# One over the standard deviation of x, spread to all partitions by way of DRAM, with every fourth token in a tile

## The chip, the cores and the metric

The kernel runs on one NeuronCore of a Trainium2 chip. The metric is the device time of one execution in microseconds (us). TensorE is called PE here, VectorE DVE, ScalarE ACT, GpSimd POOL, and SyncE SP; SP only issues DMAs in this kernel. All arithmetic is in float32.

## What is computed

x has 16 images of 128 channels and 128 x 128 tokens. Phase 1 is linear attention on the channel-normalised x, with a projection, a second normalisation and a residual:

```python
xh  = (x - mean_c(x)) / sqrt(var_c(x) + 1e-6)          # over the 128 channels of a token
q, k, v = split(w_qkv @ xh)                             # 4 heads of 32
q = softmax(q, over the 32 of a head) * 32**-0.5
k = softmax(k, over all tokens of an image)
context = k @ v.T / n                                   # per head
out = w_out @ (context.T @ q) + b_out
x1  = x + (out - mean_c) * rsqrt(var_c + 1e-5) * g
```

Phase 2 runs a recurrence over 2048 tokens of each of 64 rows, `y = sigmoid(bn(W @ ln(x1)) + V @ y)`, and adds y to x1. The change touches phase 1 alone.

## The kernel before

**Tiling.** Phase 1 works on chunks of 512 tokens, each [128 channels x 512], 32 chunks per image and 512 in all. Each chunk is cut into TL = 4 tiles of 128 tokens, tile t being tokens 128t to 128t + 127. The means over channels are taken out of the weights at the start, so that only the factor 1/std of each token is still needed.

**Steps.** Every engine runs one loop of steps, written out by hand as `step(S)`. In step s an engine works on several chunks at once: `S.has(lag)` guards the work on chunk s - lag, and `S.upto(lag)` is the count that a semaphore has when that chunk's work is done. Lags 0 to 4 belong to the attention pass of an image; lags A2 = 39 and up (`A2 + 1`, `A2 + 2` ...) belong to the second pass, on an image whose context matrix is complete. So both passes run together from step 39 to step 517; the last image's second pass ends in a `tail`. Each engine takes the operations of its step strictly in the order in which they are written, and waits on semaphores of the others. No planner stands behind that order. On PE alone a weight load (PEld) runs beside the matmul before it.

**The first normalisation, step by step.** SP loads chunk s + 4 (line 590, `load_a1`, line 560, xin with four buffers). PE transposes chunk s into bank 1, tokens on partitions (lag 0, line 655, four transposes). DVE takes statistics of each token (lines 1048 and 1079, into mv). POOL adds the epsilon and takes the power -0.5 (lines 960 and 964, rstd, the last operations of POOL's step). ACT copies the transposed chunk out of PSUM (line 838, xTs). One step later POOL multiplies it by rstd, with the factor per partition (line 949, xhT, lag 1), and PE transposes that back to channels on partitions (line 732, lag 1, the last group of PE's step). One more step later ACT copies it out of PSUM (line 814, xh, lag 2, the first operation of ACT's step), and PE multiplies by the k weights (line 691, bank k_b) and by the q weights (line 701, bank q_b).

**The rest of the attention pass.** DVE takes the maximum of k (line 1103), the maximum of q (line 1108), updates the running maximum (line 1116) and subtracts (line 1120). ACT takes exp of k (line 858, ek) and of q (line 825). PE transposes ek (line 685, lag 3), ACT copies it (line 843, ekT), and PE adds ekT times [xhT, 1] to G (line 677, lag 4); the column of ones, written once at the start, gives the sum of k's softmax. DVE sums q (line 1133), POOL divides (line 928, qhT), PE transposes it (line 708) and ACT copies it into q_image (line 864).

**The second pass.** PE takes o = M q (line 664), ACT squares it (line 822), DVE sums (line 1071), POOL takes 1/std (lines 938 and 942), ACT multiplies (line 850, onT), PE transposes back (line 671), DVE adds the residual (line 1065, x1o) and SP stores it (`store_x1`). PE transposes x1o (line 715, lag A2 + 2), DVE takes its statistics (lines 1127 and 1141, smv), and one step later POOL takes 1/std of those (lines 918 and 923, srstd), which are the first operations of POOL's step. ACT multiplies (line 832, thT) and PE adds the Gram matrix (line 724).

**Order on POOL** in a step: 918, 923 (srstd), 928 (qhT), 938, 942 (orstd), 949 (xhT), 953 (a copy), 960, 964 (rstd). **Order on PE**: 655, 664, 671, 677, 685, 691, 701, 708, 715, 724, 732. **Order on DVE**: 1048, 1065, 1071, 1079, 1098, 1103, 1108, 1116, 1120, 1127, 1133, 1141, 1147. **Order on SP**: load_a1, load_q, store_x1, load_x2, each behind a wait, all on one DMA queue.

At the very start SP also loads the weights; line 553 spreads the 128 values of `b_out` to all partitions (`b_out.partition_broadcast(C)`, b_rows).

## Time and profile before

| | |
|---|---|
| median of 3 runs | 4873.88 us (4871.43 to 4877.39) |
| the profiled execution: its own time, its span | 4873.73 us, 4871.9 us |
| share of the span busy: PE, DVE, ACT, POOL | 96%, 87%, 80%, 78% |
| instructions | 147190 |
| DMA | 822 MB, mean 169 GB/s |

The page's 40 slices are 122 us each; phase 1 fills the first 30, phase 2 the last 10. Busy times are per engine and overlap each other, so their sum means nothing; what counts is which engine, or which chain of waits from engine to engine, comes round slowest in a step. In the timeline a row gives the start, the time until the end of the last of its xN instructions, the engine, the line, the tile written and the tiles read, and in brackets how long the engine had been idle and who released it.

### The profile page before, as it was taken

The page shows a single profiled execution, that of the slowest core. Times are in us where ns is not written, and L with a number is a line of the kernel's source. Part 1 is how long each engine was busy: PE and PEld are TensorE (multiplying, and loading weights), DVE is VectorE, ACT ScalarE, POOL GpSimd, SP SyncE. Part 2 cuts the span into 40 slices and gives each one's busy share as a digit, 9 for nine tenths or more (in the row PEclk, how much of TensorE's full clock was granted, in tenths as well). Part 3 has the DMA queues.
Part 4 walks back from the last instruction along what each step waited for, and adds up shares of the span by engine and source line. Part 5 has one row for each costly group of instructions (what it writes and reads, how often), then busy time and mean ns, then how long its engine had stood idle before and what let it go on. Part 6 is the DMA issues. An engine that isn't in the chain of part 4 may idle for free. (4 is left out here: it accounts for less than half of the span.)

```text
span 4871.9 us, 147190 instructions
## 1 busy us (share of the span) xinstructions
PE 4689.2 (96%) x38254; PEld 4401.2 (90%) x38254; DVE 4238.5 (87%) x13980; ACT 3898.1 (80%) x10332; POOL 3782.9 (78%) x5129
## 2 busy tenths in 40 slices
PE   7899999999999999999999999999988899999996
PEld 6799999999999999999999999999977899999996
DVE  7899999999999999999999999999976788888884
ACT  5688888888888888888888888888867677777774
POOL 5688888888888888888888888888866377777775
PEclk9999999999999999999999999999999899999998
DMA  2255555555555555555555555555548499999999
GB/s 59 87 150 151 150 145 145 149 146 149 145 149 145 148 146 147 146 147 146 147 147 147 147 147 147 147 148 150 150 117 245 147 271 274 274 274 267 267 270 217
DMA packets 1849192, 822.43 MB, mean 169 GB/s; under 512 B 1251680, under 2 KB 1776864, under 8 KB 1844576
## 3 DMA queue, kind: packets, MB, share of 16 engines
q1 hardware_dynamic: 1844704, 818.82, 63.4%
q14 instruction: 215, 1.76, 0.1%
q10 hardware_dynamic: 4224, 1.05, 0.1%
q8 instruction: 49, 0.80, 0.1%
HBM read 415.96 MB, written 269.48 MB: 141 GB/s over the span
## 5 line engine op out<-in xcount | busy, mean ns | idle before, releaser
L531 POOL TENSOR_TENSOR x_t<-x_t,y 128x512 f32<-128x512 f32 x512 | 777.6, 1544 | 292.8 <-ACT y L447 292.8
L447 ACT ACTIVATE y<-bank,zbias 128x128 f32<-128x128 f32 x2112 | 775.5, 367 | 258.2 <-PE bank L424 75.6
L424 PE MATMUL bank<-y,VT 128*128 128x128 f32 x4216 | 878.4, 290 | 0.8 <-ACT y L447 0.7
L406 PE MATMUL bank<-th_t,WzT 128*128 128x128 f32 x4224 | 822.4, 277 | 41.5 <-DVE th_t L482 41.1
L701 PEld LDWEIGHTS bank<-WqT,xh 128*128 128x128 f32 x4096 | 538.4, 192 | 245.3 <-issue 245.3
L482 DVE TENSOR_TENSOR th_t<-x_t,bank 128x512 f32<-128x512 f32 x528 | 545.8, 1034 | 169.6 <-PE bank L406 119.1
L406 PEld LDWEIGHTS bank<-th_t,WzT 128*128 128x128 f32 x4224 | 645.4, 194 | 45.9 <-issue 26.7
L850 ACT ACTIVATE onT<-bank,orstd 128x128 f32<-128x128 f32 x1920 | 547.3, 368 | 137.9 <-POOL orstd L942 137.4
L424 PEld LDWEIGHTS bank<-y,VT 128*128 128x128 f32 x4216 | 629.5, 188 | 9.8 <-ACT y L447 2.2
L832 ACT ACTIVATE thT<-bank,srstd 128x128 f32<-128x128 f32 x1920 | 547.3, 368 | 81.0 <-POOL srstd L923 51.5
L964 POOL TENSOR_TENSOR rstd<-veps,minus_half 128x4 f32<-128x4 f32 x512 | 530.8, 1037 | 76.4 <-POOL veps L960 1.9
L928 POOL TENSOR_TENSOR qhT<-qs,q_inv 128x512 f32<-128x512 f32 x512 | 536.7, 1048 | 62.3 <-DVE q_inv L1147 62.2
L923 POOL TENSOR_TENSOR srstd<-veps,minus_half 128x4 f32<-128x4 f32 x480 | 497.7, 1037 | 83.5 <-POOL veps L918 83.3
L677 PE MATMUL bank<-xhT,ekT 128*128 128x129 f32 x4096 | 541.5, 274 | 0.0
L701 PE MATMUL bank<-WqT,xh 128*128 128x128 f32 x4096 | 540.2, 275 | 0.0
L942 POOL TENSOR_TENSOR orstd<-veps,minus_half 128x4 f32<-128x4 f32 x480 | 483.2, 1007 | 71.1 <-POOL veps L938 3.1
L949 POOL TENSOR_TENSOR xhT<-xTs,rstd 128x512 f32<-128x512 f32 x512 | 532.4, 1040 | 0.2
L691 PE MATMUL bank<-xh,WkT 128*128 128x512 f32 x1024 | 525.2, 595 | 0.0
L822 ACT ACTIVATE sq<-bank 128x512 f32<-128x512 f32 x480 | 286.6, 597 | 285.9 <-PE bank L664 285.9
L724 PE MATMUL bank<-thT 128*128 128x129 f32 x3840 | 510.6, 275 | 2.9 <-ACT thT L832 2.2
L664 PE MATMUL bank<-MT,qin 128*128 128x128 f32 x3840 | 507.6, 275 | 3.6 <-ACT onT L850 3.6
L677 PEld LDWEIGHTS bank<-xhT,ekT 128*128 128x128 f32 x4096 | 497.7, 191 | 0.0
(147 smaller groups left out, 11446.5 us busy)
## 6 DMA issues: line engine op xcount, KB each, us to landing
x_t<-x_scratch SPq DMA_DIRECT2D x34, 4096.0 KB, 15.1
xin<-in_x SPq DMA_DIRECT2D x512, 256.0 KB, 2.9
qin<-q_image SPq DMA_DIRECT2D x512, 256.0 KB, 2.7
x2in<-in_x SPq DMA_DIRECT2D x512, 256.0 KB, 2.9
out<-x_t SPq DMA_DIRECT2D x248, 512.0 KB, 7.6
x_scratch<-x1o SPq DMA_DIRECT2D x768, 128.0 KB, 2.1
x_scratch<-x1o SPq DMA_DIRECT2D x512, 64.0 KB, 1.8
r_t<-r_scratch SPq DMA_DIRECT2D x68, 64.0 KB, 2.0
```

Source lines behind the costliest of these rows:

```text
L406: i = pe.matmul(z_b[c][g % 2][:, u * CC:(u + 1) * CC], WzT[:], th_t[c][:, g % 2, u, :], start=(u == 0), stop=False, skip_group_check=True)
L424: pe.matmul(z_b[c][g % 2][:, u * CC:(u + 1) * CC], VT[:], last, start=False, stop=(u == GS - 1), skip_group_check=True).then_inc(pre_ps[c], 1)
L447: act.activation(y[c][:, g % RING, u, :], z_b[c][g % 2][:, u * CC:(u + 1) * CC], ACT.Sigmoid, bias=zbias[:]).then_inc(y_sb[c], 1)
L482: dve.tensor_tensor(th_t[c][:, g % 2], x1_t[c][tile][:, :, h * GS:(h + 1) * GS].rearrange("p q u -> p u q"), r_b[c][g % 2][:].rearrange("p ...
L531: pool.tensor_tensor(dst, dst, y[c][:, g % RING, :, :].rearrange("p u q -> p q u"), ALU.add).then_inc(slot_free[c], 1)
L677: i = pe.matmul(G, ekT[:, S.slot(4, 2), tile(t)], xhT[:, S.slot(4, 4), t, :], start=False, stop=False, skip_group_check=True)
L701: i = pe.matmul(q_b[:, tile(t)], xh[:, S.slot(2, 2), tile(t)], WqT[:], start=True, stop=True)
L832: i = act.activation(thT[:, p, t, 0:C], x1T_b[:, t * C:(t + 1) * C], ACT.Copy, scale=srstd[:, p, t:t + 1])
L850: i = act.activation(onT[:, p, t * C:(t + 1) * C], o_b[:, t * C:(t + 1) * C], ACT.Copy, scale=orstd[:, p, t:t + 1])
L928: pool.tensor_tensor(qhT[:, S.slot(4, 2), :].rearrange("q (h d) -> q h d", d=DH), qs[:, S.slot(4, 4), :].rearrange("q (h d) -> q h d", d=D ...
L949: pool.tensor_tensor(xhT[:, S.slot(1, 4), :, 0:C], xTs[:, p, :].rearrange("n (t c) -> n t c", c=C), rstd[:, p, :].unsqueeze(2).to_broadcas ...
L964: pool.tensor_tensor(rstd[:, p, :], veps[:, 0, :], minus_half[:], ALU.pow).then_inc(x_rstd, 1)
```

## The change

The factor 1/std is no longer put on the transposed chunk. POOL's rstd [128 partitions x 4] of a chunk is written to a row of 512 values in DRAM, and read back from there to all 128 partitions (`rows`), so that POOL can multiply xin itself (channels on partitions) by the row. The transposes of xin and of ek now take tokens t, t + 4, t + 8 ... as tile t, so that the four values of a partition are neighbours in the row. G is formed from the unscaled xTs, with rstd put on ekT by ACT (four activations with a scale instead of one copy), and the column of ones becomes the column of std, which DVE writes as the reciprocal of rstd.

PE's four transposes of line 732 and ACT's copy of line 814 are gone. POOL's multiplication moves from behind orstd (lag 1) to between srstd and qhT (lag 2), with waits for xin, for the row and for the q matmul of two steps before. SP's step begins with the row's write, then load_a1 (for chunk s + 2, behind the multiplication of chunk s - 2), load_q, the row's read, and then the stores and loads of before.

```diff
--- before.py
+++ after.py
@@ -77,6 +77,9 @@
+    row_s = nc.dram_tensor("row_scratch", (2, CH), F32).ap()
...
@@ -173,10 +178,11 @@
         xin = sa("xin", [C, 4, CH])
         bn6 = sa("bn6", [C, TL, 6])
         mv = sa("mv", [C, 2, TL, 2])
-        rstd = sa("rstd", [C, 2, TL])
+        rstd = sa("rstd", [C, 4, TL])
+        rows = sa("rows", [C, 2, CH])
         w_mean = sa("w_mean", [C, 3])
-        xTs = sa("xTs", [C, 2, CH])
-        xhT = sa("xhT", [C, 4, TL, C + 1])
+
+        xTs = sa("xTs", [C, 4, TL, C + 1])
         xh = sa("xh", [C, 2, CH])
         nmax = sa("nmax", [C, 2])
         ncmax = sa("ncmax", [C, 1])
@@ -211,7 +217,7 @@
-        kx_b, oq_b = bank[6], bank[7]
+        ekT_b, oq_b = bank[6], bank[7]
@@ -585,9 +591,21 @@
             def image(b, steps, halves):
                 for s in range(steps):
                     S = Step(b, s)
-                    if S.has(-4):
-                        sp.wait_ge(xT_ps, S.upto(0))
-                        load_a1(*of(b, s + 4))
+                    if S.has(1):
+
+                        row = row_s[S.slot(1, 2)]
+                        sp.wait_ge(x_rstd, S.upto(1))
+                        settle(sp)
+                        if S.has(3):
+                            sp.wait_ge(xh_sb, S.upto(3))
+                            settle(sp)
+                        sp.dma_start(row.rearrange("(p t) -> p t", t=TL), rstd[:, S.slot(1, 4), :]).then_inc(
+                            row_st[S.slot(1, 2)], 16)
+                    if S.has(-2):
+                        if S.has(2):
+                            sp.wait_ge(xh_sb, S.upto(2))
+                            settle(sp)
+                        load_a1(*of(b, s + 2))
                     if S.has(A2 - 4):
                         sp.wait_ge(qh_sb, S.upto(A2 - 4))
                         settle(sp)
@@ -595,13 +613,17 @@
                             sp.wait_ge(o_ps, S.upto(A2))
                         settle(sp)
                         load_q(of(b, s - A2 + 4)[1])
+                    if S.has(1):
+                        sp.wait_ge(row_st[S.slot(1, 2)], 16 * S.in_slot(1, 2))
+                        settle(sp)
+                        sp.dma_start(rows[:, S.slot(1, 2), :], row.partition_broadcast(C)).then_inc(row_in[S.slot(1, 2)], 16)
                     if S.has(A2 + 1):
                         sp.wait_ge(x1_sb, S.upto(A2 + 1))
                         store_x1(halves[s >= D + 1], *of(b, s - A2 - 1))
                     if S.has(A2 - 3):
                         load_x2(*of(b, s - A2 + 3))
 
-            for i in range(4):
+            for i in range(2):
                 load_a1(0, i)
             image(0, NC, (0, 0))
             image(1, NC, (0, 0))
@@ -652,7 +674,7 @@
                     if S.has(1):
                         pe.wait_ge(xT_sb, S.upto(1))
                     for t in range(TL):
-                        i = pe.transpose(xT_b[:, tile(t)], xin[:, S.slot(0, 4), tile(t)], ident[:])
+                        i = pe.transpose(xT_b[:, tile(t)], xin[:, S.slot(0, 4), t::TL], ident[:])
                     i.then_inc(xT_ps, 1)
                 if S.has(A2):
                     pe.wait_ge(q_in[S.slot(A2, 4)], 16 * S.in_slot(A2, 4))
@@ -672,17 +694,18 @@
                     i.then_inc(on_ps, 1)
                 if S.has(4):
                     pe.wait_ge(g_res, S.upto(4))
+                    pe.wait_ge(x_std, S.upto(4))
                     pe.wait_ge(ekT_sb, S.upto(4))
                     for t in range(TL):
-                        i = pe.matmul(G, ekT[:, S.slot(4, 2), tile(t)], xhT[:, S.slot(4, 4), t, :], start=False, stop=False,
+                        i = pe.matmul(G, ekT[:, S.slot(4, 2), tile(t)], xTs[:, S.slot(4, 4), t, :], start=False, stop=False,
                                       skip_group_check=True)
                     i.then_inc(g_ps, 1)
                 if S.has(3):
                     pe.wait_ge(ek_sb, S.upto(3))
-                    if S.has(2):
-                        pe.wait_ge(xh_sb, S.upto(2))
-                    for t in range(TL):
-                        i = pe.transpose(kx_b[:, tile(t)], ek[:, S.slot(3, 2), tile(t)], ident[:])
+                    if S.has(4):
+                        pe.wait_ge(ekT_sb, S.upto(4))
+                    for t in range(TL):
+                        i = pe.transpose(ekT_b[:, tile(t)], ek[:, S.slot(3, 2), t::TL], ident[:])
                     i.then_inc(ekT_ps, 1)
                 if S.has(2):
                     pe.wait_ge(xh_sb, S.upto(2))
@@ -702,6 +725,8 @@
                     i.then_inc(q_ps, 1)
                 if S.has(4):
                     pe.wait_ge(q_nrm, S.upto(4))
+                    if S.has(5):
+                        pe.wait_ge(qh_sb, S.upto(5))
                     if S.has(A2 + 1):
                         pe.wait_ge(x1_sb, S.upto(A2 + 1))
                     for t in range(TL):
@@ -724,13 +749,6 @@
                         i = pe.matmul(gram, thT[:, S.slot(A2 + 4, 2), t, 0:C], thT[:, S.slot(A2 + 4, 2), t, :], start=False, stop=False,
                                       skip_group_check=True)
                     i.then_inc(gram_ps, 1)
-                if S.has(1):
-                    pe.wait_ge(ln, S.upto(1))
-                    if S.has(3):
-                        pe.wait_ge(ekT_sb, S.upto(3))
-                    for t in range(TL):
-                        i = pe.transpose(kx_b[:, tile(t)], xhT[:, S.slot(1, 4), t, 0:C], ident[:])
-                    i.then_inc(xh_ps, 1)
                 if S.at(3) or S.at(4) or S.at(5):
                     if S.has(2):
                         pe.wait_ge(q_sub, S.upto(2))
@@ -807,11 +825,6 @@
                 act.copy(d, bank[2][:, i * C:(i + 1) * C]).then_inc(wT_sb, 1)
 
             def step(S):
-                if S.has(2):
-                    act.wait_ge(xh_ps, S.upto(2))
-                    if S.has(4):
-                        act.wait_ge(q_ps, S.upto(4))
-                    act.copy(xh[:, S.slot(2, 2), :], kx_b[:]).then_inc(xh_sb, 1)
                 if S.at(4):
                     act.wait_ge(gT_ps, S.b)
                     act.copy(GT[:], q_b[:, 0:C]).then_inc(gT_sb, 1)
@@ -833,14 +846,18 @@
                     i.then_inc(thT_sb, 1)
                 if S.has(0):
                     act.wait_ge(x_bn, S.upto(0))
-                    if S.has(2):
-                        act.wait_ge(ln, S.upto(2))
-                    act.copy(xTs[:, S.slot(0, 2), :], xT_b[:]).then_inc(xT_sb, 1)
+                    if S.has(4):
+                        act.wait_ge(g_ps, S.upto(4))
+                    act.copy(xTs[:, S.slot(0, 4), :, 0:C], xT_b[:].rearrange("n (t c) -> n t c", c=C)).then_inc(xT_sb, 1)
                 if S.has(3):
                     act.wait_ge(ekT_ps, S.upto(3))
                     if S.has(5):
                         act.wait_ge(g_ps, S.upto(5))
-                    act.copy(ekT[:, S.slot(3, 2), :], kx_b[:]).then_inc(ekT_sb, 1)
+                    act.wait_ge(x_rstd, S.upto(3))
+                    for t in range(TL):
+                        i = act.activation(ekT[:, S.slot(3, 2), t * C:(t + 1) * C], ekT_b[:, t * C:(t + 1) * C], ACT.Copy,
+                                           scale=rstd[:, S.slot(3, 4), t:t + 1])
+                    i.then_inc(ekT_sb, 1)
                 if S.has(A2):
                     p = S.slot(A2, 2)
                     act.wait_ge(o_rstd, S.upto(A2))
@@ -921,6 +938,12 @@
                         pool.wait_ge(s_kept, S.upto(A2 + 5))
                     pool.wait_ge(s_var, S.upto(A2 + 3))
                     pool.tensor_tensor(srstd[:, p, :], veps[:, 2, :], minus_half[:], ALU.pow).then_inc(s_rstd, 1)
+                if S.has(2):
+                    pool.wait_ge(x_in[S.slot(2, 4)], 16 * S.in_slot(2, 4))
+                    if S.has(4):
+                        pool.wait_ge(q_ps, S.upto(4))
+                    pool.wait_ge(row_in[S.slot(2, 2)], 16 * S.in_slot(2, 2))
+                    pool.tensor_tensor(xh[:, S.slot(2, 2), :], xin[:, S.slot(2, 4), :], rows[:, S.slot(2, 2), :], ALU.mult).then_inc(xh_sb, 1)
                 if S.has(4):
                     pool.wait_ge(q_rec, S.upto(4))
                     if S.has(6):
@@ -940,14 +963,6 @@
                         pool.wait_ge(o_nrm, S.upto(A2 + 2))
                     pool.wait_ge(o_var, S.upto(A2))
                     pool.tensor_tensor(orstd[:, p, :], veps[:, 1, :], minus_half[:], ALU.pow).then_inc(o_rstd, 1)
-                if S.has(1):
-                    p = S.slot(1, 2)
-                    pool.wait_ge(x_rstd, S.upto(1))
-                    pool.wait_ge(xT_sb, S.upto(1))
-                    if S.has(5):
-                        pool.wait_ge(g_ps, S.upto(5))
-                    pool.tensor_tensor(xhT[:, S.slot(1, 4), :, 0:C], xTs[:, p, :].rearrange("n (t c) -> n t c", c=C),
-                                       rstd[:, p, :].unsqueeze(2).to_broadcast([C, TL, C]), ALU.mult).then_inc(ln, 1)
                 if S.has(A2 + 3):
                     pool.wait_ge(s_rstd, S.upto(A2 + 3))
                     pool.tensor_copy(r_all[:, bass.ds((S.upto(A2 + 3) - 1) * TL, TL)], srstd[:, S.slot(A2 + 3, 2), :]).then_inc(s_kept, 1)
@@ -958,10 +973,10 @@
                         pool.wait_ge(x_rstd, S.upto(1))
                     settle(pool)
                     pool.tensor_scalar(veps[:, 0, :], mv[:, p, :, 1], 1e-6, None, ALU.add).then_inc(x_var, 1)
-                    if S.has(2):
-                        pool.wait_ge(ln, S.upto(2))
+                    if S.has(4):
+                        pool.wait_ge(ekT_sb, S.upto(4))
                     pool.wait_ge(x_var, S.upto(0))
-                    pool.tensor_tensor(rstd[:, p, :], veps[:, 0, :], minus_half[:], ALU.pow).then_inc(x_rstd, 1)
+                    pool.tensor_tensor(rstd[:, S.slot(0, 4), :], veps[:, 0, :], minus_half[:], ALU.pow).then_inc(x_rstd, 1)
 
             def tail(S):
                 if S.has(4):
...
@@ -1086,6 +1099,11 @@
                     dve.reciprocal(small[:, 5:6], G[:, C:C + 1]).then_inc(img_rz, 1)
                     dve.wait_ge(img_rz, S.b)
                     dve.tensor_scalar(Gs[:], G[:, 0:C], small[:, 5:6], DH ** -0.5 / N, ALU.mult, ALU.mult).then_inc(gs_sb, 1)
+                if S.has(1):
+                    dve.wait_ge(x_rstd, S.upto(1))
+                    if S.has(5):
+                        dve.wait_ge(g_ps, S.upto(5))
+                    dve.reciprocal(xTs[:, S.slot(1, 4), :, C], rstd[:, S.slot(1, 4), :]).then_inc(x_std, 1)
                 if S.has(3):
                     dve.wait_ge(al_sb, S.upto(3))
                     if S.has(4):
```

## Rows read from the trace of the kernel before

**Rows 1.** The page, part 1: busy us, share of the span, instructions by engine.
```profile
PE 4689.2 (96%) x38254; PEld 4401.2 (90%) x38254; DVE 4238.5 (87%) x13980; ACT 3898.1 (80%) x10332; POOL 3782.9 (78%) x5129
```
**Rows 2.** Stretches: us, busy (instructions) of PE, PEld, DVE, ACT, POOL, PEclk, DMA share, GB/s.
```profile
20.00:240.00 220.00, 193.09 (x1416) 165.38 (x1415) 183.28 (x636) 141.33 (x301) 139.71 (x172) 1.00 0.24 71
...
2000.00:3000.00 1000.00, 992.34 (x8142) 923.12 (x8141) 918.54 (x3524) 851.84 (x2246) 820.91 (x1259) 1.00 0.55 147
```
**Rows 3.** Timeline of one step of both passes.
```profile
2002.84 1.14 ACT L832 ACTIVATE thT<-bank,srstd 128x128 f32<-128x128 f32 x4
...
2003.14 1.02 PE L691 MATMUL bank<-xh,WkT 128*128 128x512 f32 x2
...
2004.32 0.62 ACT L843 COPY ekT<-bank 128x512 f32<-128x512 f32 x1
...
2005.10 0.69 DVE L1108 TENSOR_REDUCE q_mx<-bank 128x16 f32<-128x512 f32 x1 [0.20 <-PE bank L701]
...
2006.66 0.60 PE L732 MATMUL bank<-ident,xhT 128*128 128x128 f32 x4
...
2006.99 0.47 PEld L655 LDWEIGHTS bank<-ident,xin 128*128 128x128 f32 x4
2007.10 0.60 PE L655 MATMUL bank<-ident,xin 128*128 128x128 f32 x4
...
2007.34 0.62 ACT L814 COPY xh<-bank 128x512 f32<-128x512 f32 x1
...
2007.81 0.37 DVE L1141 BATCH_NORM_AGGREGATE smv<-s 128x2 f32<-128x6 f32 x4
...
2008.41 0.23 POOL L918 TENSOR_SCALAR veps<-smv 128x4 f32<-128x4 f32 x1 [0.70 <-DVE smv L1141]
...
2008.81 1.04 POOL L923 TENSOR_TENSOR srstd<-veps,minus_half 128x4 f32<-128x4 f32 x1 [0.17 <-POOL veps L918]
...
2009.82 1.05 POOL L928 TENSOR_TENSOR qhT<-qs,q_inv 128x512 f32<-128x512 f32 x1
...
2010.20 1.02 PE L691 MATMUL bank<-xh,WkT 128*128 128x512 f32 x2
```
**Rows 4.** Instructions of lines 918 and 949: ns min/median/max, first and last start.
```profile
L918 POOL TENSOR_SCALAR veps<-smv x279: 227/228/230, 1005.4 to 2994.9; 128x4 f32<-128x4 f32 x140
L918 POOL TENSOR_SCALAR veps<-smv x480: 227/228/230, 237.4 to 3651.7; 128x4 f32<-128x4 f32 x160
L949 POOL TENSOR_TENSOR xhT<-xTs,rstd x512: 1037/1040/1045, 21.0 to 3594.9; 128x512 f32<-128x512 f32 x171
```
**Rows 5.** Waits, 1000 to 3000 us: who waited for whom, us, times, longest.
```profile
POOL veps L918 <- DVE smv L1141: 172.9, 279, 0.8
```
**Rows 6.** Groups by line, the page and 1000 to 3000 us: busy us, mean ns, idle before.
```profile
L531 POOL TENSOR_TENSOR x_t<-x_t,y 128x512 f32<-128x512 f32 x512 | 777.6, 1544 | 292.8 <-ACT y L447 292.8
...
L655 PEld LDWEIGHTS bank<-ident,xin 128*128 128x128 f32 x1116 | 130.5, 141 | 0.1
...
L1147 DVE RECIPROCAL q_inv<-q_sum 128x16 f32<-128x16 f32 x279 | 61.4, 220 | 0.0
```
**Rows 7.** Timeline where POOL released PE, and SP issued without a wait.
```profile
2223.93 0.89 DVE L1048 BATCH_NORM_STATS2 bn<-bank 128x6 f32<-128x128 f32 x4 [3.46 <-issue]
...
2226.31 0.39 SPq L578 DMA_DIRECT2D x_scratch<-x1o  x1
...
2226.89 0.37 SPq L579 DMA_DIRECT2D x_scratch<-x1o  x1
...
2227.66 1.04 POOL L949 TENSOR_TENSOR xhT<-xTs,rstd 128x512 f32<-128x512 f32 x1
...
2228.76 0.66 PE L732 MATMUL bank<-ident,xhT 128*128 128x128 f32 x4 [0.88 <-POOL xhT L949]
```
**Rows 8.** DMA issues, start and 1000 to 3000 us: count, KB each, us to landing.
```profile
W_in<-in_L_ffn_W SPq DMA_DIRECT2D x1, 64.0 KB, 2.1
...
b_rows<-in_L_conv_b_out SPq DMA_DIRECT2D x1, 64.0 KB, 5.4
...
x2in<-in_x SPq DMA_DIRECT2D x280, 256.0 KB, 2.8
xin<-in_x SPq DMA_DIRECT2D x279, 256.0 KB, 2.9
qin<-q_image SPq DMA_DIRECT2D x279, 256.0 KB, 2.7
```

More of the change, by code:

```diff
@@ L108, in build @@
         x_in = [sem(f"x_in{i}") for i in range(4)]
-        xT_ps, x_bn, xT_sb, x_mv, x_var, x_rstd, ln = (
-            sem(s) for s in ("xT_ps", "x_bn", "xT_sb", "x_mv", "x_var", "x_rstd", "ln"))
-        xh_ps, xh_sb, k_ps, kc_max, k_max, al_sb, ek_sb, ekT_ps, ekT_sb, g_res, g_ps = (
-            sem(s) for s in ("xh_ps", "xh_sb", "k_ps", "kc_max", "k_max", "al_sb", "ek_sb", "ekT_ps", "ekT_sb", "g_res", "g_ps"))
+        xT_ps, x_bn, xT_sb, x_mv, x_var, x_rstd, x_std = (
+            sem(s) for s in ("xT_ps", "x_bn", "xT_sb", "x_mv", "x_var", "x_rstd", "x_std"))
+        row_st = [sem(f"row_st{i}") for i in range(2)]
+        row_in = [sem(f"row_in{i}") for i in range(2)]
+        xh_sb, k_ps, kc_max, k_max, al_sb, ek_sb, ekT_ps, ekT_sb, g_res, g_ps = (
+            sem(s) for s in ("xh_sb", "k_ps", "kc_max", "k_max", "al_sb", "ek_sb", "ekT_ps", "ekT_sb", "g_res", "g_ps"))
         q_ps, q_max, q_sub, q_exp, q_tot, q_rec, q_nrm, qh_ps, qh_sb = (
@@ L1014, in _ @@
             chain(dve.memset(thT[:, :, :, C:C + 1], 1.0))
-            for i in range(4):
-                chain(dve.memset(xhT[:, i, :, C:C + 1], 1.0))
             dve.wait_ge(w_in, 8 * 16)
```

## The prediction

> **What bounds the kernel now.** I read the page first, then the stretches, then the timeline of one step, then the waits. The page [rows 1] shows PE busy for 96% of the span, DVE for 87%, ACT and POOL for about 80%; that is an average over two phases, so it only says where to look. The stretches [rows 2] narrow it: from 2000 to 3000 us, where both passes run together, PE is busy for 99%, at a granted clock of 1.00, DVE for 92%, ACT for 85%, POOL for 82%. The chain that ended last on the page covers only the end of the program and says nothing of this phase. In the timeline [rows 3] PE's k matmul (line 691) starts at 2003.14 and again at 2010.20, and the groups between stand end to end: a step is PE's own work, 7.06 us. Over 278 steps it is (2994.9 - 1005.4) / 278 = 7.156 us [rows 4]. By the busy shares DVE works 6.57 us of that, ACT 6.10, POOL 5.87.
>
> The view that decides is the one that looks harmless. POOL's step begins with line 918, which waits for DVE's smv, in 279 of 279 steps, 0.6 us each [rows 5]. Idle time on POOL costs nothing as long as nobody waits for what comes behind it. So POOL is not free to run ahead: its step is pinned to the end of DVE's step, and DVE's step to PE's q matmul (line 1108 waited for line 701, [rows 3]).
>
> **What it removes.** PE's four transposes of line 732: from 2006.66 to the next group at 2007.10, 0.44 us a step [rows 3]. That alone would take PE to 7.05 - 0.44 = 6.61 us. On ACT the copy of xh (0.62) goes, and the copy ekT (0.62) becomes four scaled pieces; four such pieces of line 832 take 1.14 [rows 3]. ACT: 1.14 - 0.62 - 0.62 = -0.10 us a step, nothing on a path, since ACT waits in each step. The memsets of ones at the start are nothing.
>
> **What it adds on DVE and POOL.** A reciprocal of 128 x 4 on DVE: at most the 0.22 us of the 128 x 16 one [rows 6], not below zero. It waits for x_rstd (POOL's last work of the step before) and for the G matmul of the step before, both long done, and stands ahead of line 1098, where DVE will have slack (below): nothing. POOL's product xhT goes and the product xh comes; in this phase both POOL products of 128 x 512 take 1.04 to 1.05 us [rows 3, 4], phase 2's takes 1.54 [rows 6]. I take 1.04, since the new one is contiguous like these, and keep 1.54 for the range. POOL's sum doesn't change. Its place does.
>
> **The moved wait.** PE's k matmul of step s now waits for POOL's xh of the same step, which stands behind 918 and 923, which wait for DVE's smv from the step before, which stands behind the k and q matmuls of that step. That closes a loop of one step, from [rows 3]:
> - line 691 to line 1108 (the q matmul's end is in it): 2005.10 - 2003.14 = 1.96
> - line 1108 to the end of line 1141, with DVE busy throughout: 2008.18 - 2005.10 = 3.08
> - smv to line 918: 0.23
> - line 918 to line 923: 0.40
> - line 923 to POOL's next product: 1.01
> - the product xh: 1.04
> - its end to PE's matmul: 2228.76 - 2228.70 = 0.06, as where POOL released PE [rows 7].
>
> Sum 7.78 us, above PE's 6.61 and DVE's 6.57 + 0.22 = 6.8. PE then stands about 1.17 us ahead of line 691 in each step, and DVE about 1.0 ahead of line 1103. Once an image DVE stands for 3.46 us with no wait in the profile [rows 7]; it still shows, less the 1.0: 2.4 / 32 = 0.08 a step. So 7.86 us a step. Behind the waiting product on POOL stand qhT, orstd and rstd: orstd ends some 2.2 us after line 691 starts, onT (1.14) 3.4 after, and PE asks for it at line 664, four more groups on, at about 3.9. That holds. PE at 6.61 of 7.86 is 84% busy; in the first stretch it was 88% busy at clock 1.00 [rows 2], so I keep that clock.
>
> **The row's way.** SP gets two more DMAs a step and three waits. The write: 128 packets of 16 B, 2 KB; W_in, 32 times that, lands in 2.1 us [rows 8], and there are some 3 us between rstd and the next xh: hidden. The read: 256 KB, from one row of 2 KB to 128 partitions. It is issued behind load_a1, which waits for the xh before, and the next xh waits for it. That is a second loop: xh's end, two issues at 0.58 each ahead of it [rows 7], the landing L, and 1.04 for the product: 2.2 + L. Behind the read on SP stand the stores and x2in, which is loaded three steps ahead, and load_a1 now comes two steps ahead instead of four: at 2.8 and 2.9 us to landing [rows 8] neither is late. L is what the trace of before does not show. From below: transfers of 256 KB land in 2.7 to 2.9. From above: the one spread of a DRAM row to all partitions, b_rows, took 5.4 for 64 KB, against 2.1 for W_in of the same size and packet count [rows 8]. If that excess of 3.3 grows with the bytes, L = 2.1 + 4 x 3.3 = 15.3. I take 5.4, the nearest row in kind and with as many packets; the bytes are what I don't know. Then this loop is 7.6, just under the other.
>
> Against that price the Trainium skill, "DMA: Bandwidth & Descriptors", section "Anatomy of one DMA", has about 2 us plus the bytes at 436 GB/s, so about 2.6 us here, an estimate. W_in agrees with it (2.1), b_rows (5.4) does not. By it this loop would be 4.8 and the result of the phase with both passes the same.
>
> In the first 41 steps, from 21.0 to 237.4 us, 5.28 each [rows 4], line 918 has no work yet, and the row's loop sets the pace: 7.6.
>
> **The sum**, against the profiled execution's 4873.7 us (the median, 4873.9, is the same to 0.2):
> - filling: the first row's write and read, 2.1 + 5.4: +8
> - 41 steps x (7.6 - 5.28): +95
> - steps 42 to 513, 471 x (7.86 - 7.156): +332
> - the last image's second pass and phase 2: 0.
>
> 4873.7 + 435 = **5309 us**. With L at 2.7 the first steps cost nothing, about 5205; with the product at 1.54 about 5540.
>
> **Rivals.** *The row's read sets the step.* It decides from L = 5.7. With the excess doubled, L = 8.7 and 10.9 us a step: 8 + 41 x 5.6 + 471 x 3.74 = +2000, 6875 us. With all of it fourfold, 17.5 us a step, 10.3 ms. For it: b_rows. Against: that is one transfer, at the start, with cold queues around it, and its row lies in a smaller piece of DRAM than 2 KB, so the 2 KB may be spread better.
>
> *PE's strided loads.* The transposes of lines 655 and 685 now load every fourth element, 16 bytes apart; today a load takes 141 ns [rows 6], and four take 0.47 us [rows 3], so that they follow each other at (0.47 - 0.14) / 3 = 0.11. No row shows a strided one. Eight a step at twice that cost 0.88, hidden in PE's 1.17; at four times 2.64, and PE's step is 9.25: 471 x 2.09 + 95, about 5960 us. The Trainium skill, "SBUF — State Buffer", Door 1, has lines of 16 bytes, and a penalty for each access that goes to a new one; by that rule every element here would pay.
>
> *Faster.* If xh were there when PE comes to line 691, PE would need 6.61, DVE 6.8 would be next, and a step some 6.85: 471 x -0.31, about 4725 us. It is decided at line 918: smv would have to come 1.2 us earlier in the step than now. The waits [rows 5] speak against it, in every step.
>
> That the change doesn't do what it says I see no way to; rstd, the row and the product are needed for the output.
>
> **Chances.** The forecast 0.56; the row's read as the bound 0.26, about half of it beyond 7200; strided loads 0.06; faster 0.07; something between 0.05. The range goes from 5150 (a short L, and 0.1 us less in the loop) to 7200 (L at twice the excess, and some), and leaves out the faster case and the far half of the row's: 0.2. The forecast's own range is 5200 to 5540. Faster by over 0.2% has 0.07, within 0.2% (about what a measurement of this kernel can tell from no change) 0.01, slower 0.92.
>
> **What would show it.** Right: PE waits for POOL's xh at line 691 in every step, about 1.2 us; DVE waits for line 691 about 1.0; POOL waits for smv as before and no longer than before; the product takes 1.04; the read lands in less than 5.7 us; a step is 7.8 to 7.9. Wrong: POOL waits for the row's DMA ahead of the product in the stretch with both passes (the row's loop); weight loads of line 655 well above 141 ns; or PE without idle time, with DVE at its limit.

## The result, and the profile after

| | before | after |
|---|---|---|
| median | 4874.14 us | 5392.64 us (5386.51 to 5396.28, 4 runs) |
| ratio, 95% interval | | 1.1062 (1.1043 to 1.1081) |
| span of the profiled execution | 4871.9 us | 5384.7 us |

The change costs 518 us; 435 were forecast. Every engine now works for a smaller share of its time than in [rows 1, 2]. The page after, part 1, and the same two stretches (us, then busy time and instructions of PE, PEld, DVE, ACT, POOL, PEclk, DMA share, GB/s):

```profile
PE 4650.3 (86%) x36206; PEld 4267.3 (79%) x36206; DVE 4244.7 (79%) x14488; ACT 3945.1 (73%) x11356; POOL 3892.7 (72%) x5129
```
```profile
20.00:240.00 220.00, 168.45 (x1085) 140.73 (x1086) 163.57 (x599) 126.63 (x325) 129.76 (x149) 0.97 0.35 96
2000.00:3000.00 1000.00, 858.43 (x6633) 774.23 (x6632) 805.74 (x3211) 755.52 (x2207) 743.70 (x1101) 1.00 0.60 161
```

Where the time lies is read from POOL's first operation with work of the second pass (line 918 before, 935 after), which marks one step each time. After, over the whole program (ns min/median/max, first and last start):

```profile
L935 POOL TENSOR_SCALAR veps<-smv x480: 227/228/229, 264.2 to 4161.7; 128x4 f32<-128x4 f32 x160
```

Against [rows 4] the first of these starts at 264.2 instead of 237.4: the first stage costs 26.8 us. From the first to the last it is 3897.5 us instead of 3414.3: 479 steps of 8.137 instead of 7.128, 483.2 us. After the last, 2.8 us remain of the 512.8 by which the spans differ. So the loss is one us in every step of both passes.

The waits from 1000 to 3000 us show who waits in those steps, and the timeline shows one of them. Waits: who waited for whom, us in total, times, longest.

```profile
POOL veps L935 <- DVE smv L1159: 363.2, 245, 1.6
PEld bank L714 <- POOL xh L946: 324.5, 245, 1.5
DVE ncmax L1121 <- PE bank L714: 309.4, 238, 1.4
```

Timeline of one step after, from PE's k matmul to the next one (in brackets the idle time before and its releaser):

```profile
2003.93 1.12 PE L714 MATMUL bank<-xh,WkT 128*128 128x512 f32 x2 [1.12 <-POOL xh L946]
...
2005.09 0.69 DVE L1121 TENSOR_REDUCE ncmax<-bank 128x1 f32<-128x512 f32 x1 [1.40 <-PE bank L714]
...
2005.98 0.69 DVE L1126 TENSOR_REDUCE q_mx<-bank 128x16 f32<-128x512 f32 x1 [0.20 <-PE bank L724]
...
2008.70 0.37 DVE L1159 BATCH_NORM_AGGREGATE smv<-s 128x2 f32<-128x6 f32 x4
...
2009.35 0.23 POOL L935 TENSOR_SCALAR veps<-smv 128x4 f32<-128x4 f32 x1 [1.51 <-DVE smv L1159]
...
2009.75 1.04 POOL L940 TENSOR_TENSOR srstd<-veps,minus_half 128x4 f32<-128x4 f32 x1 [0.18 <-POOL veps L935]
...
2010.76 1.26 POOL L946 TENSOR_TENSOR xh<-xin,rows 128x512 f32<-128x512 f32 x1
...
2012.08 1.12 PE L714 MATMUL bank<-xh,WkT 128*128 128x512 f32 x2 [1.18 <-POOL xh L946]
```

PE waits for POOL, POOL for DVE, DVE for PE, each in all or nearly all of the 245 steps of the stretch. No engine is at its limit there; the wait goes round a ring. The row's DMA has no part in it: in the whole list of that stretch it stands with 1.6 us. It is in the first stage, where POOL waited for it 41 times, 86.1 us in all (page after, parts 5 and 6):

```profile
L946 POOL TENSOR_TENSOR xh<-xin,rows 128x512 f32<-128x512 f32 x512 | 646.8, 1263 | 86.1 <-DMA rows<-row_scratch 86.1
...
rows<-row_scratch SPq DMA_DIRECT2D x512, 256.0 KB, 4.1
```

### The profile page after: what moved, and what is told of

Read it like the earlier page. It is cut to its first block and busy times, and to the rows that moved or that the text cites. A ratio compares the mean times of both kernels' runs of the same rounds, so it can differ in the third digit from the quotient of the medians.

```text
span 5384.7 us, 147789 instructions
## 1 busy us (share of the span) xinstructions
PE 4650.3 (86%) x36206; PEld 4267.3 (79%) x36206; DVE 4244.7 (79%) x14488; ACT 3945.1 (73%) x11356; POOL 3892.7 (72%) x5129
## 5 line engine op out<-in xcount | busy, mean ns | idle before, releaser
L714 PE MATMUL bank<-xh,WkT 128*128 128x512 f32 x1024 | 579.1, 648 | 584.8 <-POOL xh L946 584.7
L1121 DVE TENSOR_REDUCE ncmax<-bank 128x1 f32<-128x512 f32 x512 | 354.0, 691 | 642.4 <-PE bank L714 642.1
L946 POOL TENSOR_TENSOR xh<-xin,rows 128x512 f32<-128x512 f32 x512 | 646.8, 1263 | 86.1 <-DMA rows<-row_scratch 86.1
L714 PEld LDWEIGHTS bank<-xh,WkT 128*128 128x128 f32 x1024 | 152.8, 188 | 682.2 <-POOL xh L946 682.2
L488 DVE TENSOR_TENSOR th_t<-x_t,bank 128x512 f32<-128x512 f32 x528 | 545.4, 1033 | 172.9 <-PE bank L412 116.9
L935 POOL TENSOR_SCALAR veps<-smv 128x4 f32<-128x4 f32 x480 | 109.3, 228 | 708.2 <-DVE smv L1159 708.2
L858 ACT ACTIVATE ekT<-bank,rstd 128x128 f32<-128x128 f32 x2048 | 602.2, 407 | 0.0
L700 PE MATMUL bank<-xTs,ekT 128*128 128x129 f32 x4096 | 541.7, 274 | 0.0
L965 POOL TENSOR_TENSOR orstd<-veps,minus_half 128x4 f32<-128x4 f32 x480 | 483.2, 1007 | 71.5 <-POOL veps L961 5.1
```

What stands on the lines that cost most here:

```text
L488: dve.tensor_tensor(th_t[c][:, g % 2], x1_t[c][tile][:, :, h * GS:(h + 1) * GS].rearrange("p q u -> p u q"), r_b[c][g % 2][:].rearrange("p ...
L714: pe.matmul(k_b[:], WkT[:], xh[:, S.slot(2, 2), :], start=True, stop=True).then_inc(k_ps, 1)
L858: i = act.activation(ekT[:, S.slot(3, 2), t * C:(t + 1) * C], ekT_b[:, t * C:(t + 1) * C], ACT.Copy, scale=rstd[:, S.slot(3, 4), t:t + 1])
L946: pool.tensor_tensor(xh[:, S.slot(2, 2), :], xin[:, S.slot(2, 4), :], rows[:, S.slot(2, 2), :], ALU.mult).then_inc(xh_sb, 1)
```

## The experiments

The theory: the product's place in POOL's step, behind the wait for DVE's smv, closes the ring and makes the step. The rivals: the row's DMAs, the product's own length, the strided weight loads. The diffs here are shortened: what stands in brackets or behind three dots stands for code that is left out.

**The product first in POOL's step**

```diff
 def step(S):   # POOL
+    if S.has(2):
+        (waits; xh = xin * rows)
     if S.has(A2 + 3):
         (veps, srstd)
-    if S.has(2):
-        (waits; xh = xin * rows)
```

> Only the place of the product on POOL changes: it becomes the first operation of POOL's step, ahead of the two operations that wait for smv. Theory (the loop smv, srstd, product, k matmul, q matmul, smv sets the step at 8.16 us): the loop is cut, PE no longer waits 1.3 us a step for the product, and the next bound is DVE's 6.57 + 0.15 us or PE's 6.7; a step of 6.8 to 7.1 us, in all 4700 to 4870 us. Rival 1 (the row's read sets the step): the read's place on SP is the same, so the time stays within 2% of 5392. Rival 2 (strided loads slow PE): PE's work is the same, the time stays at 5392.

Measured: 4875.86 us, ratio to before 1.0005 (0.9996 to 1.0015). The whole loss is gone, and with it all three waits of the ring from the top of the list (1000 to 3000 us):

```profile
ACT thT L845 <- POOL srstd L946: 234.6, 274, 2.0
PEld bank L724 <- issue: 135.3, 566, 0.2
POOL xh L934 <- DMA rows<-row_scratch: 85.8, 235, 1.2
```

That the place is the cause is shown. The list is now led by ACT's wait for srstd, which POOL does behind the product; it comes back at the end. The gain over before that was expected did not come. The steps, from line 941 here, tell why the sum is zero:

```profile
L941 POOL TENSOR_SCALAR veps<-smv x480: 219/230/240, 265.3 to 3649.3; 128x4 f32<-128x4 f32 x160
```

479 steps of 7.065 us win 30 us on the 7.128 of before, and the first stage, still 28 us longer, gives them back.

**The row's read ahead of SP's two loads** (in the changed kernel, POOL's order untouched)

```diff
         sp.dma_start(row..., rstd...)          # the row's write
+        (wait for its landing; rows <- row)
     load_a1, load_q
-    (wait for its landing; rows <- row)
```

> Only SP's order changes: the row's read goes ahead of load_a1 and load_q, so it is issued some 3 us earlier in a step and no longer waits for the product before. Theory: the row is there before POOL comes to it anyway, so the stretch with both passes stays at 8.16 us a step and the whole within 0.7% of 5392 (only the first 41 steps, where POOL waits 2.1 us each for the row, can gain, at most 60 us). Rival 1: the read leaves the loop, at least 1.2 us a step, 550 us less. Rival 2: no change.

Measured: 5370.41 us, 1.1017 (1.0995 to 1.1039). The step of both passes did not move, and the ring is there as before:

```profile
POOL veps L935 <- DVE smv L1159: 363.3, 245, 1.6
PEld bank L714 <- POOL xh L946: 319.7, 245, 1.5
```

The first stage ends 16.9 us earlier (line 935 first starts at 247.3 us). So the row's way costs some 17 us of the first stage and nothing of the rest.

**The product done twice**, the first time into a tile that nobody reads:

```diff
+    pool.tensor_tensor(xd, xin, rows, ALU.mult)
     pool.tensor_tensor(xh, xin, rows, ALU.mult)
```

> POOL does the product twice, the first time into a scratch tile that nobody reads. Theory: the product lies in the loop, so 1.26 us more in each of 471 to 512 steps, 590 to 645 us more: 5985 to 6040 us. A theory of throughput (POOL busy 6.1 of 8.16 us a step has room for 1.26 more) expects no change; strided loads as the cause expect no change either.

Measured: 6412.57 us in one run, 1020 more than the changed kernel, where some 600 were expected. The timeline holds a step of the expected length:

```profile
2000.20 0.23 POOL L936 TENSOR_SCALAR veps<-smv 128x4 f32<-128x4 f32 x1 [3.08 <-DVE smv L1163]
...
2001.62 1.26 POOL L949 TENSOR_TENSOR xd<-xin,rows 128x512 f32<-128x512 f32 x1
...
2009.57 0.23 POOL L936 TENSOR_SCALAR veps<-smv 128x4 f32<-128x4 f32 x1 [1.51 <-DVE smv L1163]
...
2020.42 0.23 POOL L936 TENSOR_SCALAR veps<-smv 128x4 f32<-128x4 f32 x1 [3.00 <-DVE smv L1163]
```

From 2000.20 to 2009.57 it is 9.37, the 8.15 of above and 1.22. The next one takes 10.85. The stretches say why (PEclk is the last number but two):

```profile
2030.00:2040.00 10.00, 7.66 (x63) 6.99 (x62) 7.18 (x29) 6.13 (x19) 7.30 (x10) 1.00 0.36 107
2040.00:2050.00 10.00, 7.72 (x48) 6.46 (x47) 5.51 (x25) 6.12 (x19) 7.29 (x10) 0.83 0.53 153
2050.00:2060.00 10.00, 7.60 (x62) 6.93 (x62) 7.28 (x30) 6.36 (x20) 7.30 (x10) 1.00 0.37 101
```

PE's granted clock falls to 0.83 in the middle one of these stretches: for a part of it PE runs at the lower of its two levels, 1.2 GHz instead of 2.4. Ahead of its k matmul PE had stood for 2.3 us (at 2004.15); in the changed kernel it stands for 1.1 us there and keeps 1.00. Since PE's own groups lie in the ring, each fall is paid for. So 1.22 us more on POOL is 1.22 us more a step, as the theory says; over 512 steps that is 625 us. The other 400 fit the clock: of the 479 steps of both passes, the 206 that hold no time at the lower level take 9.3 us at the median, the others 10.9 on average, and what all steps take above 9.3 adds up to some 410 us. No run took the two apart.

**Tiles of neighbours, as before the change**, so that the row is written in pieces of 4 bytes:

```diff
-    row.rearrange("(p t) -> p t", t=TL)
+    row.rearrange("(t p) -> p t", t=TL)
-    pe.transpose(..., xin[:, ..., t::TL], ident)    # and ek
+    pe.transpose(..., xin[:, ..., tile(t)], ident)
```

> Tiles of 128 neighbouring tokens as in the kernel before, so that PE's loads are contiguous again and the row is written 4 bytes at a time, 512 packets instead of 128 of 16 bytes. Theory: neither is in the loop; loads go back from 209 to 141 ns with no effect, the write takes longer but is needed only some 3 us later; within 0.7% of 5392. Rival 2 (strided loads): most of the 518 us comes back. Rival 1: slower by what the write adds.

Measured: 7676.12 us, 1.5747 (1.5715 to 1.5778). A miss of 2300 us. SP's waits, and the write and the read of one row in its timeline:

```profile
SPq L227 <- DMA row_scratch<-rstd: 813.3, 156, 8.2
```
```profile
2007.60 0.37 SPq L602 DMA_DIRECT2D row_scratch<-rstd  x1
...
2018.33 0.34 SPq L619 DMA_DIRECT2D rows<-row_scratch  x1
```

Between them lie 10.7 us, load_a1 and load_q among them. From 1000 to 3000 us SP stood for the write's landing twice in the changed kernel, 0.9 us in all; here 156 times, 5.2 us each. The same 2 KB in 512 pieces instead of 128 makes SP the bound, and the loads behind it late (ACT stands for 5.4 us behind load_q at 2020.23). The granted clock was 0.84 from 1000 to 2000 us; how much of the loss is the clock's was not taken apart. The next run keeps the write in 128 pieces and has none of this loss. So the every-fourth-token tiles are what makes this write bearable; they are not decoration.

**Contiguous weight loads without that write**

```diff
-    pe.transpose(..., xin[:, ..., t::TL], ident)    # and ek
+    pe.transpose(..., xin[:, ..., tile(t)], ident)
```

> The changed kernel with tiles of 128 neighbouring tokens on PE, and the row still written 16 bytes a partition. It leaves out that the factors fit their tokens: the row's values stand in another order than xin's tokens. Every instruction, size and wait is that of the changed kernel but for the step of PE's loads. Theory: PE has 1.3 us of idle time a step ahead of the k matmul, the loads go from 209 to 141 ns and nothing else changes: within 0.4% of 5392. Rival 2 (strided loads carry the loss): most of the 518 us comes back.

Measured: 5390.11 us, 1.1059 (1.1037 to 1.1082), the changed kernel's time. Its load, and that of the changed kernel, 1000 to 3000 us (busy us, mean ns):

```profile
L677 PEld LDWEIGHTS bank<-ident,xin 128*128 128x128 f32 x980 | 114.2, 141 | 0.3
```
```profile
L677 PEld LDWEIGHTS bank<-ident,xin 128*128 128x128 f32 x980 | 136.7, 206 | 0.3
```

A strided load takes 206 ns instead of 141, eight of them 0.5 us a step of PEld, which runs beside PE; what is left of that for PE is hidden in its wait.

**The product with four factors**

```diff
-    xin, rows, ALU.mult
+    xin as (t n), rows[:, 0:TL] repeated over n, ALU.mult
```

> The changed kernel, where POOL's product takes four values of the row, each repeated 128 times, in place of 512 of its own. It leaves out the other 508 factors. Theory: the product goes from 1.26 to the 1.04 us that the product of the kernel before took with such an operand, and lies in the loop: 471 x 0.22 = 104 us less, 5280 to 5295 us. If the second operand is not what made it 1.26, the time stays at 5392; if the product is not in the loop, the product is shorter and the time stays.

Measured: 5280.17 us, 1.0834 (1.0812 to 1.0856), as expected. The product's group:

```profile
L946 POOL TENSOR_TENSOR xh<-xin,rows 128x512 f32<-128x512 f32 x252 | 261.8, 1039 | 0.0
```

1.04 us instead of 1.26, and 112 us less: 512 x 0.22 = 113. The product's length lies in the ring one to one, and it is the second full operand that makes it long.

**Both: product first, and the read ahead of the two loads**

> Both moves together: the product first on POOL, and the row's read ahead of load_a1 and load_q on SP. In the run with the product first the step was 7.07 us, and POOL waited 0.36 us for the row in 235 of 283 steps, so there the row's loop (product, two loads issued, the read's issue, 4.1 to land, product) should be the bound. Theory: with the read first that loop goes too, the next bounds are DVE's 6.57 + 0.15 and PE's 6.7; a step of 6.8 to 6.95 us, 4740 to 4830 us in all. Rival (something on PE, ACT or DVE holds the step at 7.0, the row only just waits with it): 4840 to 4880.

Measured: 5183.65 us, 1.0639 (1.0622 to 1.0657). A miss: 350 us above the expected range. Two edits that lost nothing alone make a new wait together:

```profile
ACT q_image L881 <- DMA qin<-q_image: 276.3, 185, 2.4
...
PE bank L693 <- ACT q_image L881: 183.4, 183, 2.5
```

The timeline shows SP issue the write, wait for it, and only then go on:

```profile
2012.87 0.34 SPq L602 DMA_DIRECT2D row_scratch<-rstd  x1
...
2017.01 0.33 SPq L607 DMA_DIRECT2D rows<-row_scratch  x1
...
2018.23 0.47 SPq L572 DMA_DIRECT2D qin<-q_image  x1
...
2022.71 0.59 ACT L881 COPY q_image<-bank 128x512 f32 x1 [2.36 <-DMA qin<-q_image]
```

load_q comes 5.4 us behind the write. ACT's copy overwrites the piece of q_image that load_q reads, so it waits until that has landed, and PE waits for ACT. At the ring's 8.15 us a step there was room for SP to stand; at 7.0 there is none.

The same with **contiguous weight loads**, to see whether these cost something once the ring is open:

> As the run with both moves, with tiles of neighbouring tokens on PE (the factors do not fit their tokens, as above). Where PE is near the bound the strided loads should count: about 0.05 us for each of two groups of four, 0.1 us a step, 47 us less than with both moves alone if PE binds, nothing if DVE or another loop does.

Measured: 5188.93 us, 1.0647 (1.0625 to 1.0668), no less than with strided ones. But SP sets the step in both, so this says nothing of a version in which PE would.

**load_q into the gap, load_a1 behind the read** (product first)

```diff
     (the row's write)
-    load_a1
     load_q
     (wait for the landing; the row's read)
+    load_a1
```

> As the kernel with the product first on POOL, but SP's step runs: the row's write, load_q, the row's read, load_a1. load_q, whose lateness cost the version with the read directly behind the write, fills the time in which the write lands, and load_a1, which waits for the product before, is no longer ahead of the read. Theory (the loop product, load_a1, load_q, read, landing, product held the product-first kernel at 7.07 us a step): the step falls to PE's own groups, 6.75 to 6.9 us, 470 x 0.2 = 100 us less, and about 20 less in the first stage: 4730 to 4810 us; POOL no longer waits for the row in steps of both passes. Rival 1 (DVE was as good as full there, and the row only came late beside it): 4840 to 4880, step 7.0. Rival 2 (any read ahead of load_a1 makes a load late): over 5000, with PE waiting for q_image or for xin.

Measured: 4842.86 us, 0.9937 (0.9921 to 0.9954). Faster than both kernels, but by 0.6% where the theory had 1.3 to 3%: the time and the step are those of its first rival. What holds the step is not that rival's full DVE, though, as the next part shows.

```profile
L941 POOL TENSOR_SCALAR veps<-smv x480: 219/230/244, 245.0 to 3614.2; 128x4 f32<-128x4 f32 x160
```

The first stage gains 20 us on the product-first version, as expected; the step only falls from 7.065 to 7.034, 15 us where 100 were expected. POOL still waits for the row in 142 steps, 61.5 us in all, at most 1.3:

```profile
POOL xh L934 <- DMA rows<-row_scratch: 61.5, 142, 1.3
```

**The row's write 0.25 us earlier still**

```diff
-    r_all <- srstd              # POOL, ahead of rstd
     veps, rstd
+    r_all <- srstd
```

> As the last one, and on POOL the copy of srstd into r_all stands behind rstd instead of ahead of it, so that the row's write can go 0.25 us earlier. If what is left is the row's way (rstd, write, landing, read, landing, about one step long), 0.1 to 0.25 us a step, 50 to 120 us less than the last one; if POOL no longer waits for the row there, within 15 us of it.

Measured: 4841.10 us, 0.9929 (0.9912 to 0.9945), the same as the last one. So the row's way no longer sets the step, though POOL still waits for it in half of them.

**DVE longer by a reciprocal** (product first)

```diff
+    dve.reciprocal(spare, rstd)
     dve.reciprocal(xTs[..., C], rstd)
```

> The product-first kernel with DVE's reciprocal of line 1106 done a second time into a tile that nobody reads: 0.15 us and a gap of some 0.05 more on DVE in each step, nothing else. If DVE's length set the step there, 470 x 0.2 = +95: about 4970 us. If the row's loop set it, DVE's slack takes it: 4870 to 4900.

Measured: 4906.46 us, 1.0068 (1.005 to 1.0087), 31 more than without it: between the two expectations. From its line 942 (272.4 to 3682.8) the step is 7.120, 0.055 more for the 0.2 added. Neither DVE nor the row alone sets the product-first step; about a quarter of what DVE gets comes through.

## Why the prediction was right, and where its sizes were off

**The ring** was the forecast's mechanism, and it is the one that the runs show. It can be checked term by term against the timeline above. That the total came within 83 us is in part luck: the steps of both passes cost 151 us more than forecast (483 for 332) and the first stage 76 less (27 for 103), and these errors have opposite signs.

| term | forecast | after |
|---|---|---|
| k matmul to q_mx | 1.96 | 2005.98 - 2003.93 = 2.05 |
| q_mx to the end of smv | 3.08 | 2009.07 - 2005.98 = 3.09 |
| smv to POOL | 0.23 | 2009.35 - 2009.07 = 0.28 |
| to srstd | 0.40 | 0.40 |
| to the product | 1.01 | 1.01 |
| the product | 1.04 | 2012.02 - 2010.76 = 1.26 |
| to PE | 0.06 | 0.06 |
| sum | 7.78 | 8.15 |

Of the 0.37 that was missing the product makes 0.22. The term that was mis-sized is "I take 1.04, since the new one is contiguous like these": the product's length goes by the second operand, not by contiguity. Both products of [rows 3, 4] have a factor that is repeated along the row, 1.04; the new one reads 512 factors, 1.26, between that and the 1.54 of [rows 6] that stood at the end of the range. The four-factor run shows both the cause and the price. The k matmul's row is 1.12 long here against 1.02 in [rows 3], which is its 0.09: it starts on the release, together with its weight load (both at 2003.93), which ran ahead of it before (2003.04 and 2003.14).

**The stall once an image**, taken at 0.08 a step, is there at half that size. It falls into the step behind the one shown:

```profile
2012.08 0.89 DVE L1061 BATCH_NORM_STATS2 bn<-bank 128x6 f32<-128x128 f32 x4 [2.87 <-issue]
...
2018.70 0.23 POOL L935 TENSOR_SCALAR veps<-smv 128x4 f32<-128x4 f32 x1 [1.22 <-DVE smv L1159]
```

DVE stands for 2.87 us, and from 2009.35 to 2018.70 the step takes 9.35 instead of 8.15: 1.2 us, or 0.04 in each of 32. The mean step, 8.137, has it in it, since most steps are a little shorter than the one shown (8.10 at the median). That the ring's wait on DVE, 1.3 us instead of 1.0, hides more of the stall is likely and was not tried.

**The first stage** was put at +103 us and cost 26.8. Here L was mis-sized: the read lands in 4.1 us at the median of all, and in 3.7 from 20 to 240 us, not in the 5.4 of b_rows [rows 8]; and load_q, a pitch of 0.58 in the loop, is not yet ahead of it there. The excess of b_rows does not grow with the bytes. The loop itself is there: POOL waits for the row 41 times. The 2.6 estimated from the Trainium skill ("DMA: Bandwidth & Descriptors", "Anatomy of one DMA", whose fit is for DMAs that GpSimd issues, and SP issues these) was too short by 1.5; the measured 4.1 decides, and lies below the 5.7 from which the rival with the row would have won.

**A sign that was read wrongly**: POOL was to wait for smv "no longer than before". It waits 363.2 / 245 = 1.48 us each time against 172.9 / 279 = 0.62 in [rows 5]. POOL's work in a step has hardly changed (5.87 us before, 6.07 after) and the step is a us longer; what the ring leaves over appears where POOL stands. PE's and DVE's waits, 1.3 each (PE's by its weight load), were put at 1.2 and 1.0.

**What was put at nothing**: the reciprocal took 0.15 us on DVE and no wait; the strided loads cost nothing in the ring (the run with contiguous ones); the row's write lands in 3.2 us and is hidden. By the rule of the strided rival (the Trainium skill, "SBUF — State Buffer", Door 1) every element 16 bytes from the last would pay; 206 against 141 ns agrees with that, at a price well under the twofold that was hidden anyway. The clock stayed at 1.00 as assumed in the steps of both passes; in the first stage it was 0.97, and in the run with the product twice it fell as well.

**The faster rival** named line 918 as the place where it would be decided, and the product-first run shows that this was the right place. But its 6.85 a step never came as a mean, not with the ring open (7.065), nor with the row's way shortened as well (7.034). Of the 0.44 us taken from PE little arrives. With load_a1 behind the read PE is busy for 99% of the stretch from 2000 to 3000 us and DVE for 94%:

```profile
2000.00:3000.00 1000.00, 989.50 (x7721) 899.26 (x7721) 936.95 (x3731) 864.48 (x2567) 870.33 (x1282) 1.00 0.81 188
```

The timeline of that run holds a step that PE does without a wait, and then one with a wait:

```profile
2021.06 0.64 PE L677 MATMUL bank<-ident,xin 128*128 128x128 f32 x4
...
2027.36 1.21 ACT L867 ACTIVATE onT<-bank,orstd 128x128 f32<-128x128 f32 x4
...
2027.77 0.64 PE L677 MATMUL bank<-ident,xin 128*128 128x128 f32 x4
...
2028.61 1.16 PE L686 MATMUL bank<-MT,qin 128*128 128x128 f32 x8 [0.20 <-ACT onT L867]
...
2035.06 0.64 PE L677 MATMUL bank<-ident,xin 128*128 128x128 f32 x4
```

Without a wait a step is 6.71 us: the 6.61 of the forecast, and 0.04 more for each of the two groups with strided loads, which take 0.48 to the next group instead of 0.44. So those loads cost about 0.09 us a step where PE sets it. The other step is 7.29, for here PE stands until ACT has done onT. In 144 of the 285 steps from 1000 to 3000 us the first weight load of line 686 starts 0.05 us after the end of onT; in the kernel before, onT had been done for 0.4 us or more in each of 279 steps when that load (line 664) came. So what ends last in that version is PE's own work in some steps and ACT's onT in about half of them. One wait on ACT has grown with the product's new place (the run with load_a1 behind the read, then the kernel before; 1000 to 3000 us):

```profile
ACT thT L845 <- POOL srstd L946: 205.6, 275, 1.8
```
```profile
ACT thT L832 <- POOL srstd L923: 25.2, 122, 0.3
```

srstd now stands behind the product on POOL, and thT stands ahead of onT in ACT's step. That this is what makes onT late is likely, and no run tried it. The run with the row's write made earlier, which gained nothing, fits it. Why 0.2 us more on DVE, in the version with the longer row's way, passed on a quarter stays open.

## What to carry to other kernels

An engine's idle time is free only for what doesn't stand behind it: before work is moved to an engine with slack, find the wait that this slack consists of, and put the new operation ahead of it in the written order. In such a ring every operation counts one to one and a faster transfer counts for nothing, so the ring is opened first, and the queues are looked at again after that, because a pause of SP that was hidden at a slow pace is not hidden at a fast one. Where SP had to wait for a transfer that it had just issued, a load of the same queue put into the gap made the difference between 5184 and 4843 us here. And an operation that is moved ahead delays what it passes: here srstd, and with it ACT.

## What the runs showed of the hardware

- POOL multiplies 128 x 512 in float32 in 1.04 us when one operand is repeated and in 1.26 when both are read in full, in order; the sum of phase 2, with one operand read in another order, took 1.54 [rows 6].
- A row of 2 KB in DRAM spread to 128 partitions, 256 KB, lands in 4.1 us at the median, where the plain loads of 256 KB in the same kernel take 2.9 (xin, q_image) to 3.7 (x2in). At the start of the program the spread of 64 KB took 5.4 [rows 8].
- 2 KB written to DRAM from 128 partitions land in 3.2 us in pieces of 16 bytes (2.0 with the product first); in pieces of 4 bytes SP stood for another 5.2 us behind it, on 156 occasions.
- PE loads weights with a step of 16 bytes in 206 ns instead of 141; a group of four transposes takes 0.48 us to the next group instead of 0.44.
- PE's granted clock, mean of 1000 to 2000 us, was 1.00 in the changed kernel, 0.91 with the product twice and 0.84 with tiles of neighbours. In the last two PE stood longer in a step: 2.3 us for the product and 4.6 for ACT in the timelines, against 1.1 in the changed kernel.
